# Macaron block on one core: verdict read between the feed-forwards, attention exit by channel halves, first gate tile of both feed-forwards by 128 columns

**Profile.** One profiled execution on the slowest core, in us unless ns is written; L12 is line 12 of the kernel. 1 busy time (PEld: TensorE's weight loads), 2 busy tenths in 40 slices (PEclk: granted clock), 3 DMA queues, 4 the chain that ended last, 5 costly groups with the idle time before them and its releaser, 6 DMA issues.

```text
span 503.5 us, 7748 instructions
## 1 busy us (share of the span) xinstructions
PE 481.1 (96%) x2421; PEld 361.4 (72%) x2421; DVE 309.2 (61%) x628; ACT 349.5 (69%) x640; POOL 75.9 (15%) x131
## 2 busy tenths in 40 slices
PE   6999999999999999996998899999999999999992
PEld 3787758875887588843998688758875788678851
DVE  6465557777777757679687744556455555553433
ACT  4888777878788878773657366676668666767663
POOL 4401001431142203054310111000100010000000
PEclk9999999999999999999999999999999999999997
DMA  8990000000000000000000000011000200020002
GB/s 291 357 331 30 1 0 2 1 2 1 0 0 0 0 1 0 1 1 1 1 0 1 2 1 0 1 40 43 0 0 0 83 0 0 0 85 1 1 0 89
DMA packets 13408, 17.22 MB, mean 34 GB/s; under 512 B 1408, under 2 KB 6528, under 8 KB 13376
## 3 DMA queue, kind: packets, MB, share of 16 engines
q1 hardware_dynamic: 13376, 16.85, 10.1%
HBM read 12.65 MB, written 4.19 MB: 33 GB/s over the span
## 4 chain that ended last, share of the span: by engine, by line
PE 89%; DVE 4%; ACT 3%; issue 1%; DMA 1%; POOL 0%; SPq 0%; ACTq 0%; DVEq 0%; POOLq 0%
PE bank L375 65%; PE bank L389 14%; PE bank L433 2%; PE bank L355 2%; PE bank L460 2%; PE bank L333 1%; DMA stage<-in_L_ffn_w_up_dram 1%; DVE doubled L720 1%; PE bank L442 1%; ACT stage L613 1%; DVE x_res L750 1%; PE bank L450 1%; ACT stage L622 0%; DVE h_st L685 0%; SPq L287 0%
## 5 line engine op out<-in xcount | busy, mean ns | idle before, releaser
L375 PE MATMUL bank<-t_xhi,t_wgate 128*128 128x512 f32 (+1 forms) x352 | 137.3, 401 | 0.8 <-ACT t_xhi L521 0.8
L375 PE MATMUL bank<-t_xhi,t_wup 128*128 128x512 f32 (+1 forms) x352 | 135.2, 395 | 0.0
L375 PE MATMUL bank<-t_xlo,t_wup 128*128 128x512 f32 (+1 forms) x352 | 134.8, 394 | 0.0
L375 PE MATMUL bank<-t_xlo,t_wgate 128*128 128x512 f32 (+1 forms) x352 | 134.8, 394 | 0.0
L729 DVE SCALAR_TENSOR_TENSOR inter<-bank,up_scale,silu 128x512 f32<-128x512 f32 (+1 forms) x88 | 66.0, 751 | 111.9 <-PE bank L375 111.9
L720 DVE SCALAR_TENSOR_TENSOR doubled<-signs,inter 128x512 int16<-128x512 bf16 (+1 forms) x120 | 84.2, 701 | 53.9 <-ACT signs L565 28.7
L538 ACT ACTIVATE signs<-inter 128x512 bf16<-128x512 f32 (+1 forms) x88 | 55.5, 630 | 61.5 <-DVE inter L729 61.5
L544 ACT ACTIVATE ints<-doubled 128x512 int8<-128x512 int16 (+1 forms) x120 | 75.3, 627 | 17.1 <-DVE doubled L720 17.1
L389 PE MATMUL bank<-t_wdown,t_q 128*128 128x512 bf16 (+1 forms) x352 | 77.6, 379 | 0.0
L375 PEld LDWEIGHTS bank<-t_xhi,t_wgate 128*128 128x128 f32 (+1 forms) x352 | 65.1, 186 | 17.2 <-issue 1.0
L375 PEld LDWEIGHTS bank<-t_xlo,t_wup 128*128 128x128 f32 (+1 forms) x352 | 65.5, 186 | 16.3
(11 more groups left out here) (72 smaller groups left out, 430.0 us busy)
## 6 DMA issues: line engine op xcount, KB each, us to landing
out_dram<-x_res SPq DMA_DIRECT2D x16, 256.0 KB, 2.0
x_res<-in_L_attn_x_dram SPq DMA_DIRECT2D x3, 1024.0 KB, 9.3
stage<-in_L_ffn_w_gate_dram SPq DMA_DIRECT2D x10, 256.0 KB, 6.7
stage<-in_L_ffn_w_up_dram SPq DMA_DIRECT2D x10, 256.0 KB, 6.7
stage<-in_L_ffn_w_down_dram SPq DMA_DIRECT2D x10, 256.0 KB, 7.7
x_res<-in_L_attn_x_dram SPq DMA_DIRECT2D x4, 256.0 KB, 3.4
stage<-in_L_ffn_w_gate_dram SPq DMA_DIRECT2D x1, 192.0 KB, 6.7
stage<-in_L_ffn_w_up_dram SPq DMA_DIRECT2D x1, 192.0 KB, 7.5
```

Source lines behind the costliest of these rows:

```text
L375: last = nc.tensor.matmul(bank[b + i % 2][0:isz[i], 0, :], w[:, k, P * i:P * i + isz[i]], m.xt[n][:, k, :], start=((k, n) == passes[0]), s ...
```

**Starting point.**

- time, median of 3 runs (lowest, highest): 506.7 us (505.79, 507.83)
- span of the profiled execution: 503.5 us
- TensorE (PE) busy: 481.1 us, 96%
- ScalarE (ACT), VectorE (DVE), GpSimd (POOL) busy: 349.5, 309.2, 75.9 us
- first gate matmul of the first feed-forward starts: 12.43 us
- GpSimd's last work before the attention's third grouping ends: 236.1 us
- TensorE's third scores start: 245.17 us
- configuration for the all-reduce of the verdict on GpSimd: 285.0 us
- a 256 KB store, from issue to landing (median): 2.0 us

**Computes.**

```python
def _L0_attn_ref(x):                       # x is (8, 256, 512)
    b, c, l = x.shape
    q = jnp.transpose(x, (2, 0, 1))
    scale = jnp.asarray(c, x.dtype) ** 0.5
    scores = jnp.einsum('lnc,lmc->lnm', q, q) / scale
    prob = jax.nn.softmax(scores, axis=-1)
    msg = jnp.einsum('lnm,lmc->lnc', prob, q)
    return x + jnp.transpose(msg, (1, 2, 0))

def _L0_ffn_ref(x, w_gate, w_up, w_down):  # weights are -s, 0 or s; INTER = 1376
    xf = x.astype(jnp.float32) / 128.0
    gate = jnp.einsum('bsh,ih->bsi', xf, w_gate)
    up = jnp.einsum('bsh,ih->bsi', xf, w_up)
    inter = jax.nn.silu(gate) * up
    inter_q = jnp.trunc(jnp.clip(inter * 128.0, -128.0, 127.0)).astype(jnp.int8)
    down = jnp.einsum('bsi,hi->bsh', inter_q.astype(jnp.float32), w_down)
    return jnp.trunc(jnp.clip(down * 128.0, -128.0, 127.0)).astype(jnp.int8)

x = x + 0.5 * _L0_ffn_ref(_layernorm(x, axis=-1), w_gate, w_up, w_down)
x = x + _L0_attn_ref(_layernorm(x, axis=-1))
x = x + 0.5 * _L0_ffn_ref(_layernorm(x, axis=-1), w_gate, w_up, w_down)
```

**Modification.** The load of the verdict into a register moves from behind the program to a place within it: for ScalarE, VectorE and GpSimd between the feed-forwards, for SyncE before the stores of the last block, for TensorE behind its last block. The reductions behind it move before the attention's end: VectorE's into its last block of the first feed-forward, GpSimd's all-reduce before its third grouping, with the cast to an integer on GpSimd. After the attention, statistics, rstd, turns and copies go by channel halves (tiles 0 and 2, then 1 and 3), the addition of epsilon goes to VectorE, and the messages of the step before stand ahead of the last turn of the probabilities. The first gate tile of both feed-forwards takes its high pass by 128 columns, one x tile at a time, and the second feed-forward's first block is taken out of the loop. At the start, x tile 0 is turned ahead of the weights.

```diff
     PARTS = [(0, 2), (2, 3), (3, 4)]
+    BY_HALF = [c + CC * n for c in range(CC) for n in range(ST // CC)]
+    IN_ORDER = list(range(ST))
     EARLY = B - ST // CC
...
+        def part_of_first(st):
+            return 1 + (st > 0) + (st > 1)
         def blocks(eng, f, body):
-            if f == 0:
-                body(f, 0, True, False)
-            with eng.Fori(1 if f == 0 else 0, NB - 1) as j:
+            body(f, 0, f == 0, False)
+            with eng.Fori(1, NB - 1) as j:
                 body(f, j, False, False)
...
+        def read_verdict(m, eng):
+            if m.ternary:
+                eng.wait_ge(m.s.verdict, 1)
+                return eng.value_load(verdict[0:1, 0:1], min_val=0, max_val=P * H)
...
                                  x_res[:, bass.ds(ST * j + st, 1), :]).then_inc(s.stored, 16)
-            with sp.Fori(0, NB) as j:
+            with sp.Fori(0, NB - 1) as j:
                 store(j)
+            other = read_verdict(m, sp)
+            store(NB - 1)
             sp.wait_ge(s.stored, 16 * NT)
+            return other
...
-            def turn_x(blk):
-                for st in range(ST):
-                    n = ST * blk + st
-                    pe.wait_ge(s.ln_done, n + 1)
+            def turn_x(blk, sts=IN_ORDER, before=0):
+                for n, st in enumerate(sts):
+                    pe.wait_ge(s.ln_done, ST * blk + before + n + 1)
                     if st < 2:
...
                     last.then_inc(s.turned_x, 1)
+            def gate_up_passes(to, w, i, part, sts, opens, closes):
+                cols = slice(P * sts[0], P * (sts[-1] + 1))
+                for k in range(KC):
+                    last = nc.tensor.matmul(to[0:isz[i], 0, cols], w[:, k, P * i:P * i + isz[i]],
+                                            m.xt[part][:, k, cols], start=(opens and k == 0),
+                                            stop=(closes and k == KC - 1))
+                return last
+            def gate_high_by_tile(blk, n, st):
+                pe.wait_ge(s.x_hi, ST * blk + n + 1)
+                return gate_up_passes(bank[GATE_BANK], m.w[0], 0, 0, [st], n == 0, len(m.xt) == 1 and n == ST - 1)
+            def rest_of_first_gate_up(blk, gate):
+                unit = blk * IT
+                at_least(pe, s.inter_done, unit)
+                up = gate_up_passes(bank[UP_BANK], m.w[1], 0, 0, IN_ORDER, True, len(m.xt) == 1)
+                if m.ternary:
+                    pe.wait_ge(s.x_lo, ST * (blk + 1))
+                    gate = gate_up_passes(bank[GATE_BANK], m.w[0], 0, 1, IN_ORDER, False, True)
+                    gate.then_inc(s.gate_ready, 1)
+                    up = gate_up_passes(bank[UP_BANK], m.w[1], 0, 1, IN_ORDER, False, True)
+                else:
+                    gate.then_inc(s.gate_ready, 1)
+                up.then_inc(s.up_ready, 1)
...
                 blk = NB * f + j
-                for i in range(IT):
+                made = isinstance(j, int) and j == 0 and not (first and not m.ternary)
+                for i in range(1 if made else 0, IT):
                     if first and m.ternary:
-                        turn_weights(i + 2)
+                        turn_weights(i + 1)
+                        if i == IT - 1:
+                            turn_weights(IT + 1)
                     gate_up(blk, i, first)
...
                 keep_clock(13)
+                turn_x(0, [0])
                 turn_weights(0)
-                turn_x(0)
+                turn_x(0, [1], 1)
+                pe.wait_ge(s.weight_ready, place[gate_slot] + 1)
+                gate_high_by_tile(0, 0, 0)
+                turn_x(0, [2], 2)
+                gate_high_by_tile(0, 1, 1)
+                turn_x(0, [3], 3)
+                gate_high_by_tile(0, 2, 2)
                 turn_weights(1)
+                gate = gate_high_by_tile(0, 3, 3)
+                pe.wait_ge(s.weight_ready, place[up_slot] + 1)
+                rest_of_first_gate_up(0, gate)
             else:
...
             turn_values(NK - 1, 1)
+            messages(NK - 2, 0)
             turn_probs(NK - 1, 1)
-            messages(NK - 2, 0)
             messages(NK - 1, 1)
             keep_clock(10)
-            turn_x(NB)
+            turn_x(NB, BY_HALF[0:1])
+            turn_x(NB, BY_HALF[1:2], 1)
+            at_least(pe, s.silu_done, NB * IT)
+            gate_high_by_tile(NB, 0, BY_HALF[0])
+            turn_x(NB, BY_HALF[2:3], 2)
+            gate_high_by_tile(NB, 1, BY_HALF[1])
+            turn_x(NB, BY_HALF[3:4], 3)
+            gate_high_by_tile(NB, 2, BY_HALF[2])
+            gate = gate_high_by_tile(NB, 3, BY_HALF[3])
+            rest_of_first_gate_up(NB, gate)
             blocks(pe, 1, ffn_block)
+            return read_verdict(m, pe)
...
-            def keep_x(blk, st):
-                act.wait_ge(s.turned_x, ST * blk + st + 1)
+            def keep_x(blk, st, n=None):
+                act.wait_ge(s.turned_x, ST * blk + (st if n is None else n) + 1)
                 nc.scalar.activation(m.xt[0][:, :, P * st:P * st + P], quarters(TURN_BANKS[st]),
...
                 for i in range(IT):
-                    if first and m.ternary:
-                        keep_weights(i + 2)
+                    if first and m.ternary and i:
+                        keep_weights(i + 1)
+                        if i == IT - 1:
+                            keep_weights(IT + 1)
                     silu_of_gate(blk, i)
...
             if m.ternary:
+                keep_x(0, 0)
                 keep_weights(0)
-                for st in range(ST):
+                for st in range(1, ST):
                     keep_x(0, st)
...
             keep_values(NK - 1, 1)
+            keep_probs(NK - 1, 1)
             load_table(ACT.Silu)
-            keep_probs(NK - 1, 1)
-            for st in range(ST):
-                keep_x(NB, st)
+            for n, st in enumerate(BY_HALF):
+                keep_x(NB, st, n)
+            other = read_verdict(m, act)
             blocks(act, 1, ffn_block)
+            return other
...
-            def ln_apply(blk, st, tile):
-                n = ST * blk + st
-                dve.wait_ge(s.ln_rstd, len(PARTS) * blk + part_of(st))
+            def ln_add_eps(st, count, value):
+                dve.wait_ge(s.ln_aggr, value)
+                nc.vector.tensor_scalar(ln_ve[:, st], ln_mv[:, st, 1], EPS, None, ALU.add).then_inc(s.ln_eps, count)
+            def ln_apply(blk, st, tile, n=None, part=None):
+                n = ST * blk + (st if n is None else n)
+                dve.wait_ge(s.ln_rstd, len(PARTS) * blk + (part or part_of(st)))
                 at_least(dve, s.turned_x, n - ST + 1)
...
-            def keep_x_rest(blk, st):
-                n = ST * blk + st
+            def keep_x_rest(blk, st, n=None):
+                n = ST * blk + (st if n is None else n)
                 dve.wait_ge(s.x_hi, n + 1)
...
                         dve.wait_ge(x_landed[n], 16 * m.loads)
+                if m.ternary and f == 0 and last:
+                    dve.wait_ge(s.checked, 1 + SLOTS)
+                    nc.vector.tensor_reduce(worst[:, 0:1], viol[:, :], AX.X, ALU.max).then_inc(s.worst_row, 1)
                 if not last and m.ternary:
...
+            def add_message(k, c, batches):
+                dve.wait_ge(s.msg_ready, CC * k + c + 1)
+                rows = x_res[:, :, bass.ds(LS * k, LS)].rearrange("p (n c) l -> p c n l", c=CC)[:, c, batches]
+                msg = quarters(MSG_BANK + c).rearrange("p g (n l) -> p n g l", l=LG)[:, batches]
+                nc.vector.tensor_tensor(
+                    rows.rearrange("p n (g l) -> p n g l", g=GR), rows.rearrange("p n (g l) -> p n g l", g=GR),
+                    msg, ALU.add).then_inc(s.msg_added, 1)
             def add_messages(k, batches):
                 for c in range(CC):
-                    dve.wait_ge(s.msg_ready, CC * k + c + 1)
-                    rows = x_res[:, :, bass.ds(LS * k, LS)].rearrange("p (n c) l -> p c n l", c=CC)[:, c, batches]
-                    msg = quarters(MSG_BANK + c).rearrange("p g (n l) -> p n g l", l=LG)[:, batches]
-                    nc.vector.tensor_tensor(
-                        rows.rearrange("p n (g l) -> p n g l", g=GR), rows.rearrange("p n (g l) -> p n g l", g=GR),
-                        msg, ALU.add).then_inc(s.msg_added, 1)
+                    add_message(k, c, batches)
+            def step_stats_of(k, st):
+                nc.vector.bn_stats(step_st[:, st, bass.ds(6 * k, 6)],
+                                   x_res[:, st, bass.ds(LS * k, LS)]).then_inc(s.step_stats, 1)
...
                 for st in range(ST):
-                    nc.vector.bn_stats(step_st[:, st, bass.ds(6 * k, 6)],
-                                       x_res[:, st, bass.ds(LS * k, LS)]).then_inc(s.step_stats, 1)
+                    step_stats_of(k, st)
...
                 first = ST // CC
-                add_messages(NK - 1, slice(0, first))
-                step_stats(NK - 1)
```

(66 more changed lines are left out.)

**Outcome.** Change in run time: -0.63%.

| | before | after |
|---|---|---|
| time, median (lowest, highest) | 506.46 us (505.79, 507.83) | 503.69 us (503.28, 503.74) |
| runs | 4 | 4 |
| span of the profiled execution | 503.5 us | 501.9 us |
| TensorE busy | 481.1 us, 96% | 483.4 us, 96% |

The ratio is 0.9937, with a 95% interval of 0.9920 to 0.9953: 0.6% faster, about 3 us. The profiled span shrank by only 1.6 us. A time is longer than its span. For the changed kernel, the difference, here called time less span, is 1.8 us in each of the four runs (1.69 to 1.84). For the kernel before, in runs taken with the first experiments, it is 3.6 us in the median (2.68 to 4.06), at a median span of 503.3 us. So about half of the gain lies where the profile has no row of an engine.

The account below looks back on a forecast made before the run. The prediction took TensorE, 96% busy, to bound the kernel and counted gains only at the joints: 506.7 - 2.2 (end) - 0.7 (attention exit) - 0.1 (start) + 0.3 (all-reduce) = 504.0 us, range 502.2 to 506.4.

Parts of the forecast that it names:

- the term for the attention's exit: After the attention: statistics by halves and narrow gate matmuls end the first gate tile's high pass near 287.2, 0.7 us saved.
- the loss counted for the all-reduce: GpSimd's all-reduce before the grouping at 241.66: 5.9 us fits before TensorE's scores, 9.8 us does not; 0.3 us lost on average.
- The end: Behind the last x_res add: SyncE's wait for TensorE's queue, behind the late verdict, goes; 2.2 us saved.
- The start: At the kernel's start: narrow matmuls fill TensorE while x is copied, weight tile 2 turns later; 0.1 us saved.
- The feared 9.8 us: Slower case, before the grouping: the all-reduce takes 9.8 us, delaying the grouping by 3 us; any slower result had chance 0.10.

**Why the prediction was right in its sum, though three of its steps missed.**

The forecast was 504.0 us and the measurement 503.69 us. The closeness is partly luck: the term for the attention's exit was too large, the loss counted for the all-reduce was not there, a gain of about 1.8 us outside the span was not in the sum at all, and 0.6 us were lost at a lower clock that the sum did not have either.

**Main cause, two halves.** TensorE no longer takes a branch of 4 us behind the last work, and VectorE's program has become longer, which takes 1.8 us off the time outside the span. Each was measured by itself. Moving the verdict alone into the kernel before gave 505.25 us, a ratio of 0.9964 (0.9950 to 0.9978). Lengthening only the part of VectorE's program that never runs, by 228 waits, gave 505.24 us, a ratio of 0.9972 (0.9957 to 0.9987). Their product is 0.9936; the full change has 0.9937. That close a match is chance, as each ratio is known to 0.0015 only. Measured from the other side the verdict is worth more: put back into the changed kernel it cost 2.7 us (506.35 against 503.69, not run side by side). In the profiles 2.5 us of this lie behind the last x_res add, where TensorE's branch took 4.52 us. Moved alone into the kernel before, the verdict gained 2.4 us there and 0.9 us were lost in the attention, where the stretch at the lower clock was longer in that profile.

From the profile before to the profile after, the span of 503.5 us became 501.9: 0.2 us later at the idle matmuls ahead of the attention, 0.6 us lost from there to the third scores, 0.1 us gained from there to the last x_res add, 2.3 us gained behind it. Time less span fell by 1.8 us. Together that is 3.4 us for these two profiles; by the medians of the times it is 2.8 us, or 3.2 us against the fifteen runs of the kernel before that were taken with the first experiments (506.93 us).

**The end: right.** The forecast said that SyncE waits 2.2 us for TensorE behind the late verdict, and that this wait goes. It went: the profile's stretch from the last x_res add to the end of the span shrank from 6.6 to 4.3 us, and with the verdict moved alone to 4.2 us. What the forecast left unsaid is why TensorE was late. Its branch around the unused program took 4.19 us, starting at 498.9 once the verdict was loaded. With TensorE's load held back behind the last add in the changed kernel, and nothing else changed, its branch started at 499.5, took 3.77 us, TensorE was again the last to drain (503.3, SyncE 501.7), and the time rose from 503.69 to 504.92 us.

**The attention exit: the forecast's 0.7 us was mis-sized, it is worth 0.1 us.** The step that failed was the time at which the high pass of the first gate tile ends. From the turning of the last values to the end of the high pass there were 14.3 us before (273.60 to about 287.9) and 14.2 us after (274.36 to 288.56). The statistics by halves did bring xn forward as forecast: 9.0 us behind the turning of the last values instead of 9.5. The narrow matmuls cost what was forecast, 0.5 us for the last four (288.06 to 288.56). What was wrong lies between: from xn to the end of the high pass the forecast had 4.6 us (282.6 to 287.2), and it took 4.8 us before and 5.2 us after. The transposes of the third and fourth x tile now stand on TensorE behind narrow matmuls, so ScalarE's four copies no longer run without a gap: they took 2.35 us from 284.42 before, and reach from 284.67 to 288.01 after.

**The start: too small to be seen.** The forecast said 0.1 us. The idle matmuls ahead of the attention start at 226.61 before and 226.79 after, and between 226.5 and 227.2 in all kernels profiled, with or without the new start. Nothing can be read from it beyond that spread.

**The all-reduce: the 0.3 us counted against it are not there.** It ran at 242.09, 5.8 us after GpSimd's last work, and the grouping behind it started at 243.00 instead of 241.66 and ended at 244.2, more than a microsecond ahead of TensorE's scores at 245.92. The feared 9.8 us was seen only at the start, where the DMA engines are 93% busy in the first 16 us; whether that makes the difference was not tested.

TensorE's third scores did come 0.75 us later, mostly for another reason: behind an idle stretch of 4.6 us TensorE worked at the lower clock level (1.2 GHz), and it stayed there longer. The granted clock in 237 to 242 us was 0.52 after and 0.66 before. Two kernels whose executed instructions are those of before (unused waits on ScalarE, or on three engines) show the long stretch too, with 0.50: their third scores come 19.3 us behind the idle matmuls, where the kernel before has 18.6. The four kernels with the early all-reduce have 19.1 to 19.4 us, so the all-reduce itself costs at most 0.2 us. The long stretch therefore occurs without the change. That the change plays no part in it is not shown: all four kernels with the early verdict have it, against three of the seven others, with one profile each.

**What the sum missed: about 1.8 us outside the span.** A time is taken apart from the span of the profiled records and is longer than it; the difference is called time less span here. The forecast worked from rows within the span and took time less span as a constant. It is not: 3.5 to 3.6 us in the median in the kernel before (single runs from 2.5 to 4.1), 1.8 us in the changed one. The change writes out one block of the second feed-forward in front of its loop, so that its first gate tile can be treated apart. That alone, without any operation added or moved, gave 505.22 us against 507.31 us (0.9963). The length of VectorE's program is enough for it: 228 never-executed waits there do the same (505.24 us against 506.8 us, 0.9972; time less span 1.74 against 3.5 us), 270 in ScalarE's and 64 in GpSimd's do nothing (1.0000 both). With the padding in VectorE's program an 8 KB instruction packet that the kernel before fetches 1.8 us behind the end of its span is no longer fetched. In all eleven kernels profiled, such a late packet and a median time less span above 3 us go together; that the packet is waited for is not shown.

In the Trainium skill, "Runtime: NRT & Kernel Launch", section "Instruction fetch mechanics", instructions come in blocks of 16 KiB. A boundary between such blocks would fit what the runs show, but the packets seen there are of 8 KB on one queue and 16 KB on the other. No run here maps a boundary: how VectorE's last instructions lie was not measured, only that one length of padding, and the written-out block, took the late packet away.

**What to carry to other kernels.**

A branch around a long unused program can cost an engine about 4 us (TensorE here, 3.6 to 4.5 us). Put what it depends on early enough that every engine takes it under other work, and look at the drain rows of the last barrier to see which engine ends the span. Compare time less span before and after: if it moves, part of the result can be the layout of the program and not the edit, and a padding of instructions that never run can show it. Splitting a pass to start it earlier gains only what the engines that feed it can bring forward; here the transposes and copies behind it took back nearly all. And before two effects are called additive, measure one of them from both sides: here the verdict was worth 1.7 us in one kernel and 2.7 us in the other.

**What the runs showed of the hardware.**

- A compare-and-branch took 0.05 to 0.06 us on four engines, but 3.6 to 4.5 us on TensorE. It did not grow with the unused program: with 478 waits more in TensorE's it took 4.07 us, against 4.19 us. ScalarE and VectorE passed 2.5 to 3.9 us between theirs and the drain.
- Loading the verdict into a register took 0.75 to 0.84 us where four engines loaded at once (497.7 in the kernel before), and 0.46 to 0.73 us elsewhere.
- GpSimd's all-reduce waited 5.8 to 6.2 us at 236 us of the span and 9.8 us at the start, for a run of 0.38 us (0.79 us in one profile).
- Four fp32r matmuls of 128 columns took 0.5 us from their start to the next matmul's; four of 512 columns take 0.9 us (289.54 to 290.46).
- Lengthening VectorE's never-executed program by 228 waits took 1.6 us off the measured time (506.8 to 505.24) and shows in no engine's row of the span.
- The stretch at the lower clock at the attention's start varies between executions of the same instructions: third scores 18.5 to 18.7 us or 19.1 to 19.4 us behind the idle matmuls.
